# Which PSUM bank takes the turned attention weights in the last group of sequences

## What was changed

Units from 16 on are the last group. There, units with odd numbers are turned into `side`, and those with even numbers into `pT` as before. The wait of a transpose is for the last copy out of the same bank, so for unit n-2 (for units 16 and 17: unit 15). Line 364 and line 525 name the bank by the function; the number of instructions is the same.

```diff
+        FREE_SIDE = UNITS * (NG - 1)
+
+        def turn_bank(n):
+
+            return side if n >= FREE_SIDE and n % 2 else pT
+
+        def turned_there_last(n):
+
+            return n - 2 if n >= FREE_SIDE + 2 else FREE_SIDE - 1 if n == FREE_SIDE + 1 else n - 1
...
                 def turn(n):
 
                     pe.wait_ge(exped, n + 1)
-                    after(pe, copied, n)
+                    after(pe, copied, turned_there_last(n) + 1)
                     for hg in range(HG):
-                        last = nc.tensor.transpose(pT[0:kn, T * hg:T * hg + T], probs[:, n % 2, hg, :], const["ident"][:])
+                        last = nc.tensor.transpose(turn_bank(n)[0:kn, T * hg:T * hg + T], probs[:, n % 2, hg, :], const["ident"][:])
                     last.then_inc(turned, 1)
...
                     dve.wait_ge(turned, n + 1)
                     after(dve, summed, (n - TURNED) // 4 + 1)
-                    nc.vector.tensor_copy(probsT[:, n % TURNED, :], pT[0:kn, :]).then_inc(copied, 1)
+                    nc.vector.tensor_copy(probsT[:, n % TURNED, :], turn_bank(n)[0:kn, :]).then_inc(copied, 1)
```

## What the kernel has to compute

```python
x = _layernorm(x + _L0_attn_ref(x, Wq, bq, Wk, bk, Wv, bv, Wo, bo))   # 16 heads of 8, 128 steps, causal, ALiBi
...
x = _layernorm(x + _L1_xattn_ref(x, ctx_1024, ctx_1024, Wq, bq, Wk, bk, Wv, bv, Wo, bo))   # 77 context rows
...
# both attentions, per sequence
attn = softmax(einsum('bhqd,bhkd->bhqk', q, k) * scale)    # the causal one adds the ALiBi bias
out = einsum('bhqk,bhkd->bhqd', attn, v)
return out @ Wo.T + bo
```

## Where the time went without the edit

| | before |
| --- | --- |
| median of three runs | 773.02 us |
| profiled execution, own time | 771.65 us |
| span of its slowest core (of 763.2 to 769.8) | 769.8 us |
| busy PE, DVE, ACT, POOL | 559.5, 563.1, 415.9, 392.9 us |
| causal, last group, 68 to 104 us: PE, DVE, ACT busy of 36 us; granted clock | 28.43, 29.94, 29.50; 0.93 |
| cross, last group, 640 to 676 us: PE, DVE, ACT busy of 36 us; granted clock | 33.63, 23.79, 22.45; 0.50 |

### Its profile

The page is one execution under the profiler, slowest core; times in us unless marked ns, Lnnn a source line. Parts: engine busy times, 40 slices in busy tenths (PEclk is TensorE's granted clock), DMA queues, the critical chain, the costliest instruction groups (busy, mean ns, idle before and its releaser), DMA issues. The chain is left out here.

```text
span 769.8 us, 11304 instructions; the slowest of 8 cores (763.2 to 769.8 us)
## 1 busy us (share of the span) xinstructions
PE 559.5 (73%) x3464; PEld 359.6 (47%) x3464; DVE 563.1 (73%) x1034; ACT 415.9 (54%) x1217; POOL 392.9 (51%) x338
## 2 busy tenths in 40 slices
PE   3688865329897466677777868584766689969895
PEld 1344535215465234455555546463543446535563
DVE  2667854665787127999999999999957555747986
ACT  1468923117454448677676767653413677617452
POOL 3446222213343318878897877959516461403452
PEclk9789955659999658999999999987886695559998
DMA  7750001000000053542706254242000000000000
GB/s 174 199 171 2 1 2 33 0 1 1 1 1 1 28 134 113 194 115 107 220 4 218 40 181 103 118 104 117 0 1 17 2 1 1 1 1 1 1 16 15
DMA packets 20183, 46.98 MB, mean 61 GB/s; under 512 B 6318, under 2 KB 9471, under 8 KB 19354
## 3 DMA queue, kind: packets, MB, share of 16 engines
q1 hardware_dynamic: 20122, 46.25, 20.2%
HBM read 45.46 MB, written 0.79 MB: 60 GB/s over the span
## 5 line engine op out<-in xcount | busy, mean ns | idle before, releaser
L2005 POOL TENSOR_TENSOR ss_push<-ss_b_all,ss_drive 128x1024 f32<-128x1024 f32 x64 | 150.5, 2354 | 25.8 <-DVE ss_drive L1481 25.1
L1879 DVE TENSOR_TENSOR_SCAN ss_state_ps<-ss_decay_ps,ss_push 128x512 f32<-128x512 f32 x128 | 150.7, 1218 | 17.4 <-ACT ss_decay_ps L1757 8.8
L1757 ACT ACTIVATE ss_decay_ps<-ss_delta,ss_neg_a 128x254 f32<-128x254 f32 x256 | 107.9, 463 | 47.1 <-DVE ss_state_ps L1879 43.9
L1890 DVE TENSOR_TENSOR ss_part<-ss_state_ps,ss_c_all 128x1024 f32<-128x1024 f32 x64 | 78.3, 1224 | 2.2
L1572 PE MATMUL ss_y_ps<-ss_folded_part,w_first_ident 128*128 128x256 f32 x128 | 45.8, 441 | 45.9 <-POOL ss_folded_part L2017 45.7
L1576 PE MATMUL ss_y_ps<-ss_part,w_first_ident 128*128 128x256 f32 x256 | 74.1, 417 | 0.0
L2017 POOL TENSOR_TENSOR ss_folded_part<-ss_part 128x256 f32<-128x256 f32 x64 | 46.8, 731 | 45.6 <-DVE ss_part L1890 45.6
L1576 PEld LDWEIGHTS ss_y_ps<-ss_part,w_first_ident 128*128 128x128 f32 x256 | 54.5, 213 | 9.1
L1342 POOL TENSOR_TENSOR em_hid_low<-em_hid,em_hid_high 128x512 f16<-128x512 f32 x24 | 27.7, 1159 | 52.4 <-ACT em_hid_high L1105 51.9
L1572 PEld LDWEIGHTS ss_y_ps<-ss_folded_part,w_first_ident 128*128 128x128 f32 x128 | 21.5, 201 | 61.9 <-POOL ss_folded_part L2017 58.7
L452 ACT ACTIVATE ca_probs<-ca_scores,ca_neg_max 128x128 f32<-128x128 f32 x128 | 45.7, 400 | 8.3 <-DVE ca_neg_max L518 8.0
(11 more groups left out here) (413 smaller groups left out, 1573.7 us busy)
## 6 DMA issues: line engine op xcount, KB each, us to landing
ss_b_all<-bc_dram SPq DMA_DIRECT2D x32, 512.0 KB, 9.9
ss_c_all<-bc_dram SPq DMA_DIRECT2D x32, 512.0 KB, 10.1
w_moe_d_gate<-d_gate SPq DMA_DIRECT2D x1, 1024.0 KB
w_moe_d_up<-d_up SPq DMA_DIRECT2D x1, 1024.0 KB
w_moe_d_down<-d_down SPq DMA_DIRECT2D x1, 1024.0 KB
w_moe_e_gate<-e_gate SPq DMA_DIRECT2D x1, 1024.0 KB, 7.3
w_moe_e_up<-e_up SPq DMA_DIRECT2D x1, 1024.0 KB, 10.3
w_moe_e_down<-e_down SPq DMA_DIRECT2D x1, 1024.0 KB, 11.8
```

Of the source, the lines that this page charges most:

```text
L1757: last = nc.scalar.activation(seq(decay_at(n)[:, i, :]), seq(delta[:, slot, h, :]), ACT.Exp, scale=neg_a[:, h, CH * c + i:CH * c + i + 1])
L1879: nc.vector.tensor_tensor_scan(flat(state_ps[:, n % SLOTS]), flat(decay_at(n)), flat(push_all[:, n % PUSHES]), 0.0, ALU.mult, ALU.add).the ...
L1890: nc.vector.tensor_tensor(part[:, first:first + 2], state_ps[:], rows, ALU.mult).then_inc(weighted, 1)
L2005: nc.gpsimd.tensor_tensor(push_all[:, first:first + 2], rows, drive[:, slot].unsqueeze(2).to_broadcast([128, 2, CH, N]), ALU.mult).then_in ...
```

## Forecast, written ahead of the run

It took TensorE's transposes waiting for VectorE's copies as the limit on the gain, at most 5.6 us, with TensorE near its limit in the cross attention. Sum: 773.0 - 1.4 (causal) - 1.5 (cross) = 770.1 us, range 766 to 774.5.

## Timing with the edit

The edit saved 0.59% of the run time.

The changed kernel took 768.37 us (median of 20 runs, lowest 766.49), the kernel before 773.58 us (median of 20, lowest 770.0). The ratio is 0.9941 with a 95% interval of 0.9924 to 0.9958: faster by 3.2 to 5.9 us of 773.6. The profiled execution took 767.13 us, with spans of 760.2 to 765.3 us; before, they were 763.2 to 769.8 us. The mean of the eight spans fell from 766.7 to 763.5 us.

What follows compares the result with a forecast made beforehand.

Steps and rivals of the forecast that it cites:

- No work changes, only a wait: Last group of each attention: no instruction added or removed, one wait moved; at most 5.6 us freed directly, 0.7% of the time.
- Where the wait stands: Causal attention: the 2.35 us wait ends with unit 30's transpose at 100.97; with its own bank it goes some 2 us earlier.
- The causal tail moves by 1.4 us, until the normalisation holds it: End of causal attention: output projection moves from about 102.5 to 101.1, where it waits for VectorE's normalisation; 1.4 us gained.
- 1 to 2 us more: Causal tail, outside the sum: without the wait it may stay at full clock and win this much besides.
- The cross attention keeps 1.5 of 2.0 us: Cross attention: 2.0 us of copy waits freed, waits for exponentials and copies take part back, 1.5 us remain.
- The way to slower, a causal stretch at half clock (784 us): Causal stretch falls to half clock, transpose sets go from 0.63 to 1.06 us; about 784 us, still within 2%.

## Review

### Why the prediction was right, and where its sum was off

The main cause: the kernel became 0.6% faster (ratio 0.9941, interval 0.9924 to 0.9958; 768.37 us against 773.58) because, near the end of each attention, TensorE no longer waits for one late VectorE copy before it turns the weights of the last unit but one. With that one wait moved alone, of 32 in an attention, the kernel's ratio was 0.9938 (0.9914 to 0.9961), and the last 16 units of the causal attention took 30.8 us against 32.7 before and 30.5 with the full change. In the cross attention the same wait gave 0.83 of 1.53 us, and the waits of its two neighbours another 0.5.

**No work changes, only a wait: right.** The prediction held that at most 5.6 us could be freed directly (3.6 us of listed waits in the causal, 2.0 us in the cross attention). The traces show 2.17 and 1.53 us won in the last groups, 3.7 us in all, inside the 3.2 to 5.9 us of the timed runs; the mean span of the cores fell by 3.2 us. The timed middle, 0.0059 x 773.6 = 4.6 us, is 0.9 us above the 3.7; no run says whether that is more than scatter.

**Where the wait stands: right.** The prediction read it at the last unit but one in the causal attention. With two banks in the last four units alone the last 16 units took 30.6 us in the causal and 36.0 us in the cross attention, against 32.7 and 37.4 before and 30.5 and 35.8 for the full change; with two banks in the first twelve of the 16 alone the causal attention gained nothing, and the cross one 0.2 us. In the steady part of the causal attention no transpose waited for a copy: the two listed waits, 1.25 and 2.35 us, are those of units 29 and 30. At the end the copy is late because VectorE's queue is: it holds a normalisation that took 1.19 us beside GpSimd, and 0.33 us when alone, and the last maxima. With two normalisations moved behind, and still one bank, the copy came 1.1 us earlier and the causal attention's last 16 units took 31.5 us instead of 32.7. Each of the four slowed VectorE instructions there, of 0.93, 0.59, 0.84 and 1.19 us, ended 0.08 us behind the end of one of GpSimd's (core 5 of the kernel before). The Trainium skill, page "SBUF — State Buffer", section "SBUF: two separate sides", says that VectorE, in some of its modes, and GpSimd share a port pair, and that one instruction holds it alone to its end. The trace agrees: the VectorE instruction is done when the GpSimd one is.

**The causal tail moves by 1.4 us, until the normalisation holds it: the order of events was right, and this is the term that was mis-sized.** The output projection indeed moved by 1.5 us and then waited 1.4 us for the normalisation. But the causal phase from its middle to its end gained 2.04 us (42.47 to 40.43), and with the clock held full in both kernels, by matmuls that nobody reads, the second bank was worth only 0.70 us (39.49 to 38.79). The prediction took 1.4 us for the order of work alone and kept the clock out of its sum, as "1 to 2 us more" beside it. The 1.4 was read from a row that stood at half clock already. Before, TensorE stood idle for 2.35 us, and then unit 30's transposes took 1.09 us at half clock (granted clock 0.50, 1.2 GHz) on six of eight cores; the last unit's took 1.06 us on all eight. After, the last unit's took 0.66 us at full clock on seven of eight. With the 2.35 us filled by matmuls that nobody reads, the clock stays full in the kernel before too, and the projection starts 1.67 us behind the late copy's start, where it was 2.42 as it stood and 0.92 with the second bank: so of its move of 1.5 us, half is order and half clock.

TensorE's idle time says the same. Ahead of units 29 and 30 and of the projection it was 1.25 + 2.35 us before, and 0.97 + 0.39 + 1.43 us after, only 0.8 us less: the wait at unit 29 was mostly replaced by one for exponentials, and the projection has a new one. The five groups of matmuls from unit 30's transposes to unit 31's took 4.40 us before and 2.72 us after by their rows (cores 5 and 3). So some 0.7 us of the gain is order, and the other 1.3 us is matmuls that run at full clock where they ran at half. They do so only for a while: on six of eight cores the clock of the changed kernel had fallen 0.4 us behind the start of the last copy, and the rest of the phase took 9.92 us against 9.79. The 2.04 us is a mean of cores whose clock differs; between the cores at half clock from there to the end, five before and six after, the difference is 2.2 us.

The Trainium skill, page "TensorE: Matmul & The Clock Gate", section "Part 1: The HAM clock gate", says that TensorE's clock has two states and that an idle engine is put back to the lower one. The trace shows the two, 0.50 and 1.00 (and 0.81 on two cores of one run), and the fall behind the idle time; that filling it keeps the full clock was measured, 31.1 against 32.8 us for the last 16 units on a typical core.

**The cross attention keeps 1.5 of 2.0 us: right,** 1.53 us on every core. Its last group runs at half clock (0.50) on all cores, before and after, so nothing is mixed in. The two waits in its steady part, 0.28 and 0.29 us, gave 0.2 us, and the two in the tail, 0.68 and 0.79 us, gave 1.3; the prediction did not say where.

**The way to slower, a causal stretch at half clock (784 us), did not come.** The steady part took 28.00 us before and 28.01 us after.

**A second bank, for its own sake, is worth little in the steady part.** 2.2 and 1.3 us came back in the tails, and 0.0 and 0.2 us in the twelve units ahead of them. The Trainium skill, page "Perfetto Trace Analysis", section "Matmuls", advises to rotate independent groups of matmuls through different PSUM banks, so that copying one out overlaps the next. The traces agree with it in the tails alone.

### What to carry to other kernels

A second buffer pays only at the places where the copy that frees the first one is late; find them by the waits of single instructions: one wait of 32 carried 1.9 of 2.2 us in the causal and 0.8 of 1.5 us in the cross attention. When TensorE stands idle before such a place, look at which clock the rows behind it ran, and price the change at both: with the clock held by filler, the same bank was worth 0.7 instead of 2.0 us. And a short stretch between two like events, read on all cores, told kernels apart whose whole times, with intervals of 0.2 to 0.5% to either side, could not.

### What the hardware showed that I had not expected

Twelve transposes of the identity, 1.53 us of work for nothing, in a gap of 2.35 us took 3.0 us off the causal attention (42.47 to 39.49 us from the middle to its end), more than the bank itself with 2.04 us. On seven cores the clock stayed full to TensorE's last matmul of the phase, 5.0 us behind the start of the last copy, and the stretch behind that copy took 8.35 instead of 9.79 us. With eight in the changed kernel's gap of 1.43 us it was 8.39 against 9.92 us, with the clock full to there on five cores and to 0.8 us before it on three. In the whole time neither gain shows: the ratio to before was 0.9983 (0.9942 to 1.0024) for the one, and for the other 0.9954 (0.9924 to 0.9983) against 0.9941 without the fill.

What decides the fall stays open. In the changed kernel all eight cores had the same gap of 1.43 us, and the clock fell within it or soon after on six and held on two. With two waits of 1.25 us, at units 29 and 30 (two normalisations moved behind, one bank), it had fallen by the last unit on seven cores and held on the eighth, where the stretch took 30.0 instead of 31.5 to 31.8 us. On two cores of the kernel with two banks in twelve units the granted clock was 0.81 in the causal attention's last group, which none of the other profiled executions showed there.

A VectorE normalisation of 128x128 took 0.33 us alone and 1.19 us beside GpSimd, on all eight cores; a copy of the same size that went before it took 0.84 instead of 0.23 us. How long such an instruction takes depends on where it meets GpSimd's: on cores 0 and 5 of the kernel before and core 3 of the changed one, each that ran beside a GpSimd instruction ended 0.08 us behind the end of it.
